# A four-layer graph network on one core: the first layer's weights are split inside the stream of graphs, its first and last orders are written out, and one group of transfers is issued singly

**Profile.** How to read it: one execution, slowest core, us unless ns; L and a number is a source line. 1 busy time by engine, 2 the same in 40 slices (tenths; PEclk the granted TensorE clock), 3 DMA queues, 4 the chain that set the end, 5 groups by cost and what they waited for, 6 DMA issues and landing times. The chain is left out here.

```text
span 3035.7 us, 69288 instructions
## 1 busy us (share of the span) xinstructions
PE 2904.2 (96%) x25360; PEld 2519.6 (83%) x25360; DVE 2319.5 (76%) x5449; ACT 1874.5 (62%) x3979; POOL 408.8 (13%) x408
## 2 busy tenths in 40 slices
PE   4899999999999999999999997999979999999997
PEld 3788888888888888888888886899968888888886
DVE  4788888888888877989999987677755766667664
ACT  3777777777777777889999987454432222222221
POOL 0111211112112111000000000111110111101010
PEclk8999999999999999999999999999999999999998
DMA  4433344444333443555555452222310111011110
GB/s 122 112 91 92 92 111 117 107 110 102 92 91 92 114 109 94 137 140 141 125 136 138 124 150 64 68 84 93 119 49 29 45 40 56 29 56 36 49 36 14
DMA packets 194394, 273.61 MB, mean 90 GB/s; under 512 B 22929, under 2 KB 103441, under 8 KB 194065
## 3 DMA queue, kind: packets, MB, share of 16 engines
q1 hardware_dynamic: 194064, 269.20, 33.4%
HBM read 92.95 MB, written 41.94 MB: 44 GB/s over the span
## 5 line engine op out<-in xcount | busy, mean ns | idle before, releaser
L982 DVE CUSTOM_DVE_ANT_0 l_prob<-l_score_bank,l_bias 128x512 f32<-128x512 f32 x1024 | 687.6, 685 | 96.1 <-PE l_score_bank L766 44.8
L862 ACT ACTIVATE l_prob<-l_prob,l_low 128x512 f32<-128x512 f32 x1024 | 731.0, 718 | 43.2 <-DVE l_low L982 40.4
L773 PE MATMUL l_turn_bank<-shared_ident,l_prob 128*128 128x128 f32 x4096 | 608.8, 276 | 16.9 <-ACT l_probT L868 7.1
L773 PEld LDWEIGHTS l_turn_bank<-shared_ident,l_prob 128*128 128x128 f32 x4096 | 481.7, 141 | 115.7 <-issue 34.2
L766 PE MATMUL l_score_bank<-l_stack 128*128 128x512 f32 x1024 | 428.2, 451 | 19.4 <-DMA l_stack<-l_parts 16.5
L868 ACT ACTIVATE l_probT<-l_turn_bank 128x512 f32<-128x512 f32 x640 | 377.9, 593 | 96.2 <-PE l_turn_bank L773 93.3
L990 DVE COPY l_probT<-l_turn_bank 128x512 f32<-128x512 f32 x384 | 262.7, 684 | 53.1 <-PE l_turn_bank L773 52.7
L786 PE MATMUL l_mix_bank<-l_probT,l_value 128*32 128x128 f32 x8192 | 277.2, 276 | 0.0
L786 PEld LDWEIGHTS l_mix_bank<-l_probT,l_value 128*32 128x32 f32 x8192 | 208.6, 110 | 52.7 <-issue 47.2
L1562 PE MATMUL l_bank<-l_mapped_hi,l_mask 128*128 128x258 f32 x1024 | 239.6, 284 | 11.1 <-DVE l_acc L1687 4.7
L766 PEld LDWEIGHTS l_score_bank<-l_stack 128*128 128x128 f32 x1024 | 182.3, 191 | 49.2 <-issue 20.8
(11 more groups left out here) (351 smaller groups left out, 7425.0 us busy)
## 6 DMA issues: line engine op xcount, KB each, us to landing
l_stack<-l_parts SPq DMA_DIRECT2D x1024, 128.0 KB, 2.4
shared_adj<-adj SPq DMA_DIRECT2D x16, 1024.0 KB, 6.7
l_x_sb<-x SPq DMA_DIRECT2D x32, 512.0 KB, 4.7
x<-l_xres SPq DMA_DIRECT2D x32, 512.0 KB, 3.2
late_adj<-adj SPq DMA_DIRECT2D x16, 1024.0 KB, 6.5
no_edge<-l_edge SPq DMA_DIRECT2D x16, 512.0 KB, 8.4
l_bias<-no_edge SPq DMA_DIRECT2D x16, 512.0 KB, 4.7
shared_adj<-no_edge SPq DMA_DIRECT2D x16, 512.0 KB, 4.6
```

The lines of the kernel that those rows point to most:

```text
L773: mm = pe.transpose(turn_bank[:, n % 2, b * P:(b + 1) * P], prob[:, n % 4, b * P:(b + 1) * P], ident[:])
L862: act.activation(prob[:, n % 4], prob[:, n % 4], ACT.Exp, bias=low[s][:, column(i):column(i) + 1], scale=-1.0, accum_out=total[s][:, colum ...
L982: dve.tensor_tensor_reduce(prob[:, n % 4], score_bank[:, n % SCORES], edges(g)[:, q], -HEAD_SCALE, 3e38, ALU.add, ALU.min, low[s][:, colum ...
```

**Starting point.**

| what | value |
|---|---|
| time, median of 3 runs | 3040.75 us (3040.36 to 3041.26) |
| the profiled execution's own time | 3039.02 us |
| its span | 3035.7 us |
| TensorE busy | 2904.2 us, 96% of the span |
| VectorE busy | 2319.5 us, 76% |
| ScalarE busy | 1874.5 us, 62% |
| GpSimd busy | 408.8 us, 13% |
| mean granted TensorE clock | 0.988 |

**Task.**

```python
def _L0_gnn_ref(x, adj_matrix, edge_attr_matrix, ...):       # L0: x and adj twice
    nx = _ln(x, ln1_g, ln1_b)
    q = (nx @ wq + bq).reshape(b, s, H, HD).transpose(0, 2, 1, 3)
    ...
    bias = jnp.where(adj_matrix > 0, 0.1 * edge_attr_matrix * adjf, -jnp.inf)[:, None]
    scores = jnp.einsum('bhqd,bhkd->bhqk', q, k) / np.sqrt(HD) + bias
    attn = jax.nn.softmax(scores, axis=-1)
    out = jnp.einsum('bhqk,bhkd->bhqd', attn, v)
    ...
    x1 = residual + (out @ wo + bo)
    n2 = _ln(x1, ln2_g, ln2_b)
    mlp = jax.nn.gelu(n2 @ w1 + b1, approximate=False) @ w2 + b2
    return x1 + mlp
...
x = _L0_gnn_ref(x, adj, adj, ...)      # encoder layer, 8 heads, with the MLP
x = _L1_gnn_ref(x, adj, ...)           # masked attention, 8 heads, layer norm
x = _L2_gnn_ref(x, adj, ...)           # masked attention, one head, layer norm
x = _L3_gnn_ref(adj, adj, x, ...)      # per-label mean, gated update, layer norm
```

**Change tried.**

`load_encoder_weights` is gone. Its transfers, splits, shift products and the making of the identity become places of the stream ("firstw", "gains", "vecs", "whi", "wlo", "shift", "addshift", "ident"). The weights land in buffers that the first graph does not use yet, and semaphores guard both sides. Two explicit lists are added, one for the first graph and most of the second, one for graphs 29 to 31 with the tail of graph 28; the patterns skip what these lists hold. In the DMA queue the first transfer is now that of graph 0's input. The four weights of the next layer 2, formerly issued together at one place, go singly at four graphs, and so do the four transfers with the inputs of its first two graphs (the subject line counts layers from one, so its layer 3 is L2 here). The arithmetic is unchanged.

```diff
+ORDERS_OPENING = {
+    "pe": """
+        shift.0@0 turna.0@0 turna.1@0 shift.1@0 shift.2@0 qk.0@0 qk.1@0 shift.3@0 shift.4@0 v.0@0 shift.5@0
+        score.0@0 shift.6@0 v.1@0 score.1@0 qk.2@0 turn.0@0 score.2@0 turn.1@0 qk.3@0 score.3@0 score.4@0
...
+    "act": """
+        whi.0@0 whi.1@0 whi.2@0 whi.3@0 fhia.0@0 fhia.1@0 whi.4@0 whi.5@0 whi.6@0 qhi.0@0 qhi.1@0 square.0@0
+        val.0@0 whi.7@0 exp.0@0 val.1@0 exp.1@0 copy.0@0 copy.1@0 exp.2@0 qhi.2@0 qhi.3@0 exp.3@0 exp.4@0
...
+    "dve": """
+        stats1.0@0 wlo.0@0 wlo.1@0 norm1.0@0 wlo.2@0 wlo.3@0 floa.0@0 floa.1@0 wlo.4@0 addshift.0@0 addshift.1@0
+        addshift.2@0 wlo.5@0 qlo.0@0 qlo.1@0 mask.0@0 noedge.0@0 wlo.6@0 stats1.0@1 edge.0@0 edge.1@0 row.0@0
+        wlo.7@0 row.1@0 edge.2@0 addshift.3@0 edge.3@0 row.2@0 norm1.0@1 row.3@0 row.4@0 row.5@0 qlo.2@0 qlo.3@0
...
+    "sp": """
+        loadx.0@0 firstw.0@0 firstw.1@0 firstw.2@0 firstw.3@0 gains.0@0 firstw.4@0 firstw.5@0 vecs.0@0
+        loadadj.0@0 vecs.1@0 loadx.0@1 stack0.0@0 stack0.1@0 stack0.2@0 stack0.3@0 storeedge.0@0 loadadj.0@1
+        stack1.0@0 stack1.1@0 stack1.2@0 stack1.3@0 stack0.0@1 stack0.1@1 stack0.2@1 stack0.3@1 stack1.3@1
+        loadx.0@2 stack1.0@1 storeedge.0@1 loadadj.0@2 stack1.1@1 stack1.2@1
+    """,
...
+ORDERS_CLOSING = {
+    "pe": """
+        qk.1@30 turn.11@29 score.16@29 turn.12@29 score.17@29 mix.2@29 turn.13@29 score.18@29 turn.14@29
...
+        mix.4@31 turn.23@31 turn.24@31 score.28@31 score.29@31 score.30@31 turn.25@31 mix.5@31 turn.26@31
+        score.31@31 turn.27@31 project.1@30 turn.28@31 turn.29@31 turn.30@31 turn.31@31 mix.6@31 mix.7@31
+        spread.0@31 spread.1@31 project.0@31 project.1@31
+    """,
...
+    "sp": """
+        stack0.3@30 stack0.2@30 stack0.1@30 stack0.0@30 store.0@28 loadx.0@31 stack1.1@30 stack1.3@30
+        loadbias.0@31 stack1.0@30 stack1.2@30 stack0.1@31 stack0.2@31 stack0.3@31 stack0.0@31 stack1.1@31
+        stack1.2@31 stack1.0@31 stack1.3@31 store.0@29 store.0@30 store.0@31
+    """,
+}
...
-        load_encoder_weights(
-            nc, ph, {k: (w[k], *split[k]) for k in split}, gains, shifts,
...
+        early_names = ("wq", "wk", "wv", "wo", "w1", "w2")
+        early = {k: gelu[:, i].rearrange("p (c m) -> p c m", m=D) for i, k in enumerate(early_names[:4])}
+        early["w2"] = bias[1][:].rearrange("p t n -> p (t n)").rearrange("p (j d) -> p j d", d=D)
+        early_rows = {k: [early[k][:, c] for c in range(CT)] for k in early_names[:3]}
+        early_rows["w1"] = [value[1][:].rearrange("p t d -> p (t d)"), raw[:].rearrange("p c n -> p (c n)")]
...
+        pieces = [(k, slice(0, CT)) for k in early_names[:4]]
+        pieces += [("w1", slice(0, 1)), ("w1", slice(1, 2)), ("w2", slice(0, FF // P // 2)), ("w2", slice(FF // P // 2, FF // P))]
+
+        needs = {"qk": 2, "v": 3, "project": 4, "up": 6, "down": 8}
...
             between = turn_over[engine]
+            explicit = opening[engine] + between + closing[engine]
+            yield from opening[engine]
             for place in halves(first, 0, graphs):
-                if place not in between:
+                if place not in explicit:
                     yield place
             yield from between
             for place in halves(second, graphs, 2 * graphs):
-                if place not in between:
+                if place not in explicit:
                     yield place
+            yield from closing[engine]
...
+                    if k == "gains":
+                        for key, to in (("ln1_g", ln1_g), ("ln1_b", ln1_b), ("ln2_g", ln2_g), ("ln2_b", ln2_b)):
+                            sp.dma_start(to[:], w[key]).then_inc(gains_loaded, 16)
...
+                    elif k == "firstw":
+                        name_ = early_names[i]
+                        if name_ in early:
+                            sp.dma_start(early[name_], w[name_].rearrange("(t p) m -> p t m", p=P))\
+                                .then_inc(early_loaded[name_], 16)
+                        else:
+                            for c in range(CT):
+                                sp.dma_start(early_rows[name_][c], w[name_][c * P:(c + 1) * P])\
+                                    .then_inc(early_loaded[name_], 16)
...
-                    if (k, g) == ("loadbias", graphs + 4):
-
+                    if (k, i) == ("stack0", 0) and graphs + 5 <= g < graphs + 9:
+
+                        n = g - graphs - 5
                         sp.wait_ge(fresh_lo, 4)
-                        for n in range(4):
-                            sp.dma_start(shared.fresh[n], w_third[n].rearrange("(t p) m -> p t m", p=P))\
-                                .then_inc(shared.fresh_loaded[n], 16)
-                    if (k, g) == ("loadbias", graphs + 14):
-                        sp.wait_ge(shared.fresh_lo, 4)
-                        for n in range(STREAMS):
+                        sp.dma_start(shared.fresh[n], w_third[n].rearrange("(t p) m -> p t m", p=P))\
+                            .then_inc(shared.fresh_loaded[n], 16)
+                    if (k, i) == ("stack0", 0) and graphs + 12 <= g < graphs + 16:
+                        n, edges_too = divmod(g - graphs - 12, 2)
+                        if edges_too:
+                            sp.wait_ge(shared.fresh_lo, 4)
+                            sp.dma_start(shared.edges[n], rows(no_edge[n])).then_inc(shared.bias_loaded.of(n), 16)
+                        else:
                             stored.wait(sp, graphs + n, 16)
                             sp.dma_start(shared.x[n], rows(out[n])).then_inc(shared.x_loaded.of(n), 16)
...
+                    if k == "shift":
+
+                        n = min(i, 3)
+                        key, shift, _ = shifts[n]
+                        start, many = shift_sums(n)
+                        pe.wait_ge(early_loaded[key], 16 if key in early else 16 * CT)
...
+                        for j in range(many) if i < 3 else range(2 * (i - 3), 2 * (i - 3) + 2):
+                            for c in range(CT):
+                                mm = pe.matmul(sums[:, start + j:start + j + 1], early_rows[key][c][:, j * P:(j + 1) * P],
+                                               shift[:, c:c + 1], start=c == 0, stop=c == CT - 1)
+                        mm.then_inc(through, 1)
...
                         mix_hi.wait(pe, g, GROUPS)
                         mix_lo.wait(pe, g, GROUPS)
                         bank = claim(pe, k, i, g)
+                        if g == 0:
+                            pe.wait_ge(early_lo, needs[k])
...
+                    if k == "whi":
+                        key, part = pieces[i]
+                        act.wait_ge(early_loaded[key], 16 if key in early else 16 * CT)
+                        if key in gains:
+                            act.wait_ge(gains_loaded, 16 * 4)
+                            for c in range(part.start, part.stop):
+                                mm = act.activation(split[key][0][:, c], early_rows[key][c], ACT.Identity,
+                                                    scale=gains[key][:, c:c + 1])
+                            mm.then_inc(early_hi, 1)
+                        else:
+                            act.activation(split[key][0][:, part], early[key][:, part], ACT.Copy).then_inc(early_hi, 1)
...
+                    if k == "wlo":
+                        key, part = pieces[i]
+                        dve.wait_ge(early_hi, i + 1)
+                        if key in gains:
+                            for c in range(part.start, part.stop):
+                                mm = dve.scalar_tensor_tensor(out=split[key][1][:, c], in0=early_rows[key][c],
+                                                              scalar=gains[key][:, c:c + 1],
+                                                              in1=split[key][0][:, c].bitcast(F32),
+                                                              op0=ALU.mult, op1=ALU.subtract)
+                            mm.then_inc(early_lo, 1)
+                        else:
+                            dve.tensor_tensor(split[key][1][:, part], early[key][:, part],
+                                              split[key][0][:, part].bitcast(F32), ALU.subtract).then_inc(early_lo, 1)
...
+                    elif k == "addshift":
+                        start, many = shift_sums(i)
+                        if i < 3:
+                            dve.wait_ge(biases_loaded, 16 * 3)
+                            dve.wait_ge(through, 3)
+                        else:
+                            dve.wait_ge(others_loaded, 16 * 6)
+                            dve.wait_ge(through, 7)
+                        vec = shifts[i][2]
+                        dve.tensor_tensor(vec[:], vec[:], sums[:, start:start + many], ALU.add).then_inc(shifted, 1)
```

More of the change, by code:

```diff
@@ L245 @@
 }
+ORDERS_OPENING = {
+    "pe": """
+        shift.0@0 turna.0@0 turna.1@0 shift.1@0 shift.2@0 qk.0@0 qk.1@0 shift.3@0 shift.4@0 v.0@0 shift.5@0
```

(118 more changed lines are left out.)

93 lines of the change are left out of this document (89 added, 4 removed).

**Forecast.** The prediction took the kernel, where the change acts, to be bound by chains of waits, not an engine's work. Opening 24, single transfers 6 and closing order 4 us summed to 34 us, giving 3007 us, range 2993 to 3023 us.

**After the run.** The kernel now needs 1.7% less time.

The changed kernel takes 2989.86 us (median of 4 runs, 2989.09 to 2990.92) where the kernel before took 3040.56 us beside it (3035.86 to 3041.26): a ratio of 0.9833 with a 95% interval of 0.9821 to 0.9845, or 50.7 us less. The profiled execution of the changed kernel took 2990.03 us, its span is 2988.2 us, 47.4 us shorter than the span before.

What follows compares the result with a forecast made beforehand.

Steps and rivals of the forecast that it cites:

- the early input: Start of graph 0: issuing its input ahead of the weights takes about 24 us of lead-in off the path.
- the stop at the inputs' transfers: 1760 to 1770 us: four large transfers issued together stop TensorE; singly, 4.4 us idle and about 1.5 us slower clock saved.
- the written-out order of the first graphs: From the first score to 120 us: the written-out order saves about 3 us of TensorE's idle stretches.
- the charge on the lead-in: Before graph 0's first score: first splits and shift products still delay graph 0, charged at 3 us.
- the weights of layer 2: Layer 2's weight transfers, moved to be issued singly: worth nothing measurable.
- the opening: Start of the kernel to 120 us: lead-in, charge and written-out order together worth 24 us.
- The lead-in: Start to first score at 53.77 us: about 24 us leave the path, less 3 us for splits and shift products.
- Transfers for layer 2 issued singly: Near 1760 to 1770 us: single transfers no longer stop TensorE, 6 us; the moved weights add nothing measurable.
- The closing order: End of layer 1, 7.6 us idle from 1870 to 1890 us: the closing order saves 4 us.
- The last graph's own chain: End of layer 1: much of the 7.6 us idle is the last graph's tail, which no order shortens.
- The strongest way to the other side: Weight and adjacency transfers delay first scores, closing order makes new waits: near 3048 us; slower by over 0.2% had 0.02.

**Why the prediction was wrong.**

The forecast was 3007 us, with 2993 to 3023 us as its range; the kernel took 2989.86 us. The direction was right, and so were the early input and the stop at the inputs' transfers. Three terms of the sum were mis-sized: the written-out order of the first graphs (3 us forecast, about 12 us measured), the charge on the lead-in (3 us forecast, none in sum) and the weights of layer 2 (nothing forecast, 3 to 5 us measured).

The main cause of the measured outcome is the opening: graph 2 starts 36.3 us earlier, and of that, 24.35 us are there when the first score starts (53.77 us before, 29.42 us after). The block of weights no longer has to end before graph 0's input is issued: the transfer leaves at 0.72 us instead of 24.80 us. With the input fetched behind the weights and the adjacency, but still without the block, the first score came at 38.47 us and the kernel took 3000.55 us; so about 15 of the 24 us came from dissolving the block and 9 us from putting the input first. The other 12 us of the opening come from the written-out order behind the first score.

- *The lead-in, about 24 us less a charge of 3 us for splits and shift products in the way.* The 24 us were right, the charge came to nothing in sum, and partly by luck. From the issue of the input to the norm the chain went from 11.1 to 11.7 us and from the transposes to the first score from 14.4 to 15.6 us, but from the start of the norm to the transposes it went from 3.4 to 1.4 us, since the norm no longer meets GpSimd's addition, a saving of 2.0 us that the prediction did not list. In all, the chain from issue to first score went from 28.97 to 28.70 us. The splits do stand in the way: GpSimd has the norm's factor ready at 7.83 us, and the norm starts at 12.41 us behind two splits on VectorE; that delay is hidden in the 11.7 us because the input's statistics begin 4.0 us after its issue, where it had been 6.3 us, and GpSimd's two steps took 1.3 us instead of 3.0 us.
- *The written-out order of the first graphs, about 3 us.* This step failed most. With the pattern that repeats from graph to graph put back behind graph 0's first chain, graph 2 started 12.25 us later and the kernel took 3004.24 us, 14.4 us more. The gain begins at one place on ScalarE: in the pattern a write that must wait for stacked transfers stands ahead of the first exponential, which then starts 8.5 us after the first score, and in the written-out order 2.3 us after it. Behind it, TensorE's waits on exponentials, on their copies and on graph 1's norm, 11.6 us together, are gone, and one new wait of 6.4 us has come. The prediction set 3 us against 16.5 us of idle time of TensorE from 54 to 120 us without asking which instruction stood ahead of the late one on its engine; and it counted no slower clock there, where with the pattern the granted clock was 0.74 from 30 to 60 us against 0.90 with the list.
- *Transfers for layer 2 issued singly, 6 us for the inputs and nothing for the weights.* For the inputs the mechanism was right and the size nearly: from graph 29 to 30 the two kernels with the inputs in a group took 51.57 and 50.83 us, and four with single transfers (the changed kernel, and it without its opening order, with its input late, or without its closing order) 44.03 to 44.22 us, so 7 us. Nothing for the weights was wrong: the graph in which they were issued together took 47.23 us before and 49.48 us with the groups put back, against 43.94 to 44.43 us in the four others, so 3 to 5 us, with a wait of TensorE of 1.6 and 2.6 us for stacked operands. With both groups put back in an otherwise changed kernel the time was 3003.31 us, 13.5 us more.
- *The closing order, 4 us.* Not settled. Without it the kernel took 2993.62 us, 3.8 us more, with intervals that overlap. From the start of graph 31 to layer 2 the kernel before and the changed one differ by 0.7 us only, and the kernel without the list is slower there (63.72 us) at a lower granted clock. The last graph's own chain stayed, as the prediction said: 7.8 us from the last product of layer 1 to the first of layer 2, where it had been 8.1 us.

In sum, the opening was put at 24 us and gave 36.3 us to graph 2; the single transfers were put at 6 us and gave some 10 to 13 us; the closing was put at 4 us and gave between 0 and 4 us. The strongest way to the other side, that weights and adjacency delay the first stacked operands, did not come: the first score waited 2.0 us for them, where it had waited 6.1 us. A delay of that kind is there later, 6.4 us at 98.6 us, and is contained in the 36.3 us.

**What to carry to other kernels.**

Where every engine works in a fixed order, ask of each early idle stretch which instruction stands at the head of the waiting engine, and whether it waits for something that the work behind it does not need; with one write moved behind three exponentials, in an order rewritten as a whole, the first exponential started 6.0 us earlier here. A block of preparation ahead of a stream holds up the first chain if the stream's first transfer is issued behind it (24.35 us here), so issue the first input first and let the preparation fill the gaps of the first chain. Large transfers that are needed much later go one by one between the small ones on which the engines wait; in a group of four, even of 256 KB each, they made TensorE wait 1.6 to 2.6 us here and cost 3 to 5 us.

**What the runs showed of the hardware.**

VectorE and GpSimd held each other up for a whole instruction. In the kernel before, the first of the four parts of graph 0's norm on VectorE took 2.43 us and the others 0.40 us, while GpSimd's addition of 2.33 us ran beside the first (timeline, where the four parts are one line, then the four parts' shortest, median and longest time in ns):

```profile
35.88 2.33 POOL L736 TENSOR_TENSOR l_xres<-l_x_sb,l_bo 128x1024 f32<-128x1024 f32 x1
35.94 3.39 DVE L968 TENSOR_SCALAR shared_norm<-l_x_sb,l_mean_var,l_rstd 128x256 f32<-128x256 f32 x4 [0.92 <-POOL l_rstd L723]
...
L968 DVE TENSOR_SCALAR shared_norm<-l_x_sb,l_mean_var,l_rstd x4: 401/402/2425, 35.9 to 38.9; 128x256 f32<-128x256 f32 x4
```

In the changed kernel, where that addition waits for the norm, all took 0.40 to 0.41 us. Which of the two loses depends on which begins first. In the kernel before and in the changed one GpSimd begins first; in the latter VectorE's second split takes 2.71 us instead of 1.29 us (timeline):

```profile
17.51 1.29 DVE L1144 SCALAR_TENSOR_TENSOR shared_w1l<-l_value,l_ln_g,shared_w1h 128x1024 fp32r<-128x1024 f32 x1 [0.34 <-ACT shared_w1h L999]
...
18.66 2.38 POOL L839 TENSOR_TENSOR l_xres<-l_x_sb,l_bo 128x1024 f32<-128x1024 f32 x1 [10.83 <-DMA l_bv_next<-L_gnn_bv]
...
19.41 2.71 DVE L1144 SCALAR_TENSOR_TENSOR shared_w1l<-l_raw,l_ln_g,shared_w1h 128x1024 fp32r<-128x1024 f32 x1
```

In the kernel whose first graphs follow the pattern again, VectorE begins 0.09 us ahead. Its split takes 1.28 us, and it is GpSimd's addition that takes 3.45 us instead of 2.38 us:

```profile
19.48 1.28 DVE L1101 SCALAR_TENSOR_TENSOR shared_w1l<-l_raw,l_ln_g,shared_w1h 128x1024 fp32r<-128x1024 f32 x1
19.57 3.45 POOL L796 TENSOR_TENSOR l_xres<-l_x_sb,l_bo 128x1024 f32<-128x1024 f32 x1 [11.68 <-DMA l_bv_next<-L_gnn_bv]
```

The Trainium skill, SBUF — State Buffer, section "SBUF: two separate sides", states that GpSimd and VectorE share a pair of ports, which VectorE uses in its two-port modes or with two inputs in SBUF, that the one which begins first keeps it for its whole instruction and that the other blocks. The three cases, with 2.43, 2.71 and 3.45 us for the one that began later, agree with it.

Traces of the same order of work differ by some microseconds. The changed kernel and the ones with the transfers issued together or without the closing list have the same instructions and the same order through layer 0, and graph 2 starts within 0.3 us in all three (153.25 to 153.52 us). At graph 16 they are 3.4 us apart (1094.13 to 1097.52 us). Even one graph can differ as much: from graph 30 to 31 three kernels with single transfers and the same closing list took 42.00, 45.36 and 45.53 us. A difference of 3 us in one trace is therefore no evidence. The step from graph 29 to 30, 7 us, is clear of it; the one from graph 19 to 20, 2.8 us before, is shown by the four kernels that lie within 0.5 us of each other there and by the 5 us when the group was put back.
